# Linear attention and mixture of experts on eight cores: k's maximum and running bound in one VectorE pass that also copies scaled k to SBUF

**Trace summary.** One profiled execution on the slowest core, in us unless ns is written; L12 is line 12 of the kernel. 1 busy time (PEld: TensorE's weight loads), 2 busy tenths in 40 slices (PEclk: granted clock), 3 DMA queues, 4 the chain that ended last, 5 costly groups with the idle time before them and its releaser, 6 DMA issues.

```text
span 426.4 us, 10997 instructions; the slowest of 8 cores (423.6 to 426.4 us)
## 1 busy us (share of the span) xinstructions
PE 395.1 (93%) x2729; PEld 260.0 (61%) x2729; DVE 388.2 (91%) x1499; ACT 341.3 (80%) x1074; POOL 360.2 (84%) x572
## 2 busy tenths in 40 slices
PE   5997798799999999999999999999999999989982
PEld 4665576666666666666666666666666555545420
DVE  4369799999999999999999999999899999888877
ACT  3456865579999898999988999998888878977983
POOL 6458554749999999999998999998889888989984
PEclk9599999999999999999999999999999999999997
DMA  6612111000111111111111011000000000010011
GB/s 147 112 54 73 51 30 47 27 1 19 36 49 52 49 52 52 52 49 52 52 50 50 4 50 52 28 25 27 27 26 27 26 26 27 25 52 25 27 49 49
DMA packets 11185, 18.40 MB, mean 43 GB/s; under 512 B 1267, under 2 KB 3059, under 8 KB 11124
## 3 DMA queue, kind: packets, MB, share of 16 engines
q1 hardware_dynamic: 10980, 17.51, 13.4%
q10 hardware_dynamic: 144, 0.20, 0.1%
HBM read 9.31 MB, written 8.39 MB: 42 GB/s over the span
## 4 chain that ended last, share of the span: by engine, by line
PE 67%; DVE 12%; issue 7%; ACT 7%; POOL 3%; DMA 2%; SPq 1%; DVEq 0%; ACTq 0%; POOLq 0%
PE pq L464 10%; PE px L510 10%; PE px L512 9%; PE px L511 9%; PE t L376 7%; PE t L427 5%; DVE acc L1057 4%; ACT prod L652 3%; PE t L382 2%; DVE st L901 1%; PE pk L413 1%; PE pq L399 1%; PE pq L401 1%; PE pq L400 1%; PE pk L415 1%
## 5 line engine op out<-in xcount | busy, mean ns | idle before, releaser
L652 ACT ACTIVATE prod<-px,gate 128x128 f32<-128x128 f32 x512 | 149.4, 399 | 13.5 <-PE px L512 12.3
L1057 DVE SCALAR_TENSOR_TENSOR acc<-px,gate,acc 128x128 f32<-128x128 f32 x312 | 105.5, 338 | 1.8
L510 PE MATMUL px<-we_h,x2h 128*128 128x512 f16 x256 | 96.9, 378 | 5.5 <-DVE acc L1057 3.0
L512 PE MATMUL px<-we_h,x2l 128*128 128x512 f16 x256 | 97.0, 379 | 0.0
L511 PE MATMUL px<-we_l,x2h 128*128 128x512 f16 x256 | 96.9, 379 | 0.0
L803 POOL TENSOR_TENSOR prod<-prod 128x1280 f32<-128x1280 f32 (+1 forms) x31 | 86.2, 2779 | 4.6 <-ACT prod L652 4.6
L751 POOL TENSOR_SCALAR xn<-xa,nmean,rs 128x128 f32<-128x128 f32 x128 | 55.8, 452 | 21.9 <-ACT rs L606 21.9
L768 POOL TENSOR_SCALAR xn<-x,nmean,rs 128x128 f32<-128x128 f32 x128 | 55.9, 452 | 0.2 <-ACT rs L606 0.2
L464 PE MATMUL pq<-mix,qt 128*128 128x256 f32 x224 | 54.3, 385 | 0.0
L510 PEld LDWEIGHTS px<-we_h,x2h 128*128 128x128 f16 x256 | 24.8, 97 | 36.6 <-issue 27.2
L811 POOL TENSOR_TENSOR prod<-prod 128x640 f32<-128x640 f32 (+1 forms) x31 | 46.0, 1483 | 0.1
(11 more groups left out here) (168 smaller groups left out, 968.1 us busy)
## 6 DMA issues: line engine op xcount, KB each, us to landing
xa<-in_x SPq DMA_DIRECT2D x32, 256.0 KB, 2.6
out<-acc SPq DMA_DIRECT2D x31, 256.0 KB, 2.0
prod<-in_L_ffn_expert_w SPq DMA_DIRECT2D x1, 512.0 KB
out<-acc SPq DMA_DIRECT2D x2, 128.0 KB, 1.7
wq<-in_L_conv_w_qkv ACTq DMA_DIRECT2D x1, 192.0 KB, 4.0
wo<-in_L_conv_w_out SPq DMA_DIRECT2D x1, 64.0 KB, 4.8
bo<-in_L_conv_b_out SPq DMA_DIRECT2D x1, 64.0 KB, 6.4
ln_s<-in_L_conv_ln_scale SPq DMA_DIRECT2D x1, 64.0 KB, 7.4
```

Source lines behind the costliest of these rows:

```text
L510: mm(bank, hi, we_h[:, w], start=True, stop=False)
L512: mm(bank, lo, we_h[:, w], start=False, stop=True).then_inc(S["exps" if half else "expv"], 1)
L652: last = af(prod[:, m % 2, e, tile_of(t)], unit_bank(m, 2 * t + 1)[:, e * P:(e + 1) * P], ACT.Copy, scale=gate[:, m % 2, t, HALF + e:HALF ...
L1057: v.scalar_tensor_tensor(out=a, in0=unit_bank(m, 2 * t)[:, e * P:(e + 1) * P], scalar=gate[:, m % 2, t, e:e + 1], in1=x2[:, m % X2, tile_o ...
```

**Timings so far.**

| | before |
|---|---|
| median of 3 runs | 428.03 us (427.84 to 428.36) |
| profiled execution: span of the slowest core | 426.4 us (8 cores: 423.6 to 426.4) |
| TensorE busy | 395.1 us, 93% |
| VectorE busy | 388.2 us, 91% |
| GpSimd busy | 360.2 us, 84% |
| ScalarE busy | 341.3 us, 80% |
| TensorE in the chain that ended last | 67% |
| VectorE in the chain that ended last | 12% |

**Task.**

```python
# x: (32, 64, 64, 128); per image 4096 tokens of 128 channels
h = layernorm(x)
q, k, v = split(h @ w_qkv)            # 4 heads of 32 channels
q = softmax(q, over the 32 channels of a head) / sqrt(32)
k = softmax(k, over the 4096 tokens of the image)
context = k^T (v / 4096)              # per head 32x32
x = x + layernorm(q @ context @ w_out + b_out) * ln_scale
t = layernorm(x)
p = softmax(t @ router_w + router_b)  # 8 experts, the best 2 kept, renormalised
x = x + sum over the 2 of p_e * (t @ expert_w[e] + expert_b[e])
```

**Patch.** One `tensor_scalar` with an accumulator takes the place of the reduction and of the single-column operation. It reads k from PSUM, multiplies by the negative scale, writes the product to a new SBUF tile `kneg` (two buffers of 128x512), and accumulates the minimum, starting from the bound of the block before, or from a large constant at an image's first block. ScalarE's exponential reads `kneg` with scale -1 in place of PSUM. TensorE's next projection of k into the bank waits for this pass alone. The new pass also waits for the exponential of the block before the last, which read its buffer. In every phase's order for VectorE the two entries `kmax` and `bound` become one, `bound`; in most phases, the main one among them, it stands where `kmax` stood.

```diff
+LARGEST = 3.0e38
...
-        dve=("x2.0 x2.1 cm x2.2 qsum kmax x2.3 r2 st1.0 st2.0 st2.1 st1.1 lo1 qmax lo2 st3.0 rk st3.1 bound top qr qsub "
+        dve=("x2.0 x2.1 cm x2.2 qsum bound x2.3 r2 st1.0 st2.0 st2.1 st1.1 lo1 qmax lo2 st3.0 rk st3.1 top qr qsub "
             "topi csum prepare mix oh"),
...
-            "weigh.2.2 rk topi weigh.2.3 weigh.3.0 kmax weigh.3.1 oh weigh.3.2 bound weigh.3.3 finish.1 cm"),
+            "weigh.2.2 rk topi weigh.2.3 weigh.3.0 bound weigh.3.1 oh weigh.3.2 weigh.3.3 finish.1 cm"),
...
-        kmax, bound, shrink = sb("kmax", [P, 2]), sb("bound", [P, 4]), sb("shrink", [P, 2])
+        bound, shrink = sb("bound", [P, 4]), sb("shrink", [P, 2])
         ket, ke = sb("ket", [P, 2, T * P]), sb("ke", [P, 2, T * P])
+        kneg = sb("kneg", [P, 2, T * P])
...
-                take(k_bank(m), (S["kmax"], m + 1), (S["kexp"], m + 1))
+                take(k_bank(m), (S["bound"], m + 1))
...
-                af(ket[:, m % 2, :], k_ps(m), ACT.Exp, bias=bound[:, m % 4:m % 4 + 1], scale=sigma[:, SG_Q:SG_Q + 1]).then_inc(S["kexp"], 1)
+                af(ket[:, m % 2, :], kneg[:, m % 2, :], ACT.Exp, bias=bound[:, m % 4:m % 4 + 1], scale=-1.0).then_inc(S["kexp"], 1)
...
-            def max_k(m):
+            def bound_k(m):
+
                 dve.wait_ge(S["kt"], m + 1)
-                at_least(dve, S["bound"], m - 1)
-                v.tensor_reduce(kmax[:, m % 2:m % 2 + 1], k_ps(m), op=ALU.max, axis=AX_X).then_inc(S["kmax"], 1)
-
-            def bound_k(m):
-
-                dve.wait_ge(S["kmax"], m + 1)
-                at_least(dve, S["kexp"], m - 3)
+                at_least(dve, S["kexp"], m - 1)
                 at_least(dve, S["shrink"], m - 2)
-                new, old, largest = bound[:, m % 4:m % 4 + 1], bound[:, (m - 1) % 4:(m - 1) % 4 + 1], kmax[:, m % 2:m % 2 + 1]
-                if m % G == 0:
-                    v.tensor_scalar(new, largest, sigma[:, SG_K:SG_K + 1], None, ALU.mult).then_inc(S["bound"], 1)
+                if m % G:
+                    dve.wait_ge(S["bound"], m)
+                    start = bound[:, (m - 1) % 4:(m - 1) % 4 + 1]
                 else:
-                    dve.wait_ge(S["bound"], m)
-                    v.scalar_tensor_tensor(out=new, in0=largest, scalar=sigma[:, SG_K:SG_K + 1], in1=old,
-                                           op0=ALU.mult, op1=ALU.min).then_inc(S["bound"], 1)
+                    start = LARGEST
+                v.tensor_scalar(kneg[:, m % 2, :], k_ps(m), sigma[:, SG_K:SG_K + 1], start, ALU.mult, ALU.min,
+                                accum_out=bound[:, m % 4:m % 4 + 1]).then_inc(S["bound"], 1)
```

More of the change, by code:

```diff
@@ L44 @@
     st1=0, xn1=1, x1t=1, hi1=1, lo1=1, q=8, kt=2, qmax=8, qsub=8, qexp=9, qsum=9, qr=9, qn=10, qt=10, qtc=10,
-    kmax=2, bound=2, kexp=3, shrink=3, ket=3, ke=3, ctx=3, csum=3, rk=3, cn=3, cturn=3, cnt=3, cv=3, cm=3, mixp=4, mix=4,
+    bound=2, kexp=3, shrink=3, ket=3, ke=3, ctx=3, csum=3, rk=3, cn=3, cturn=3, cnt=3, cv=3, cm=3, mixp=4, mix=4,
     o=11, st3=11, x2=12, st2=12, xn2=13, x2t=13, hi2=13, sub2=13, lo2=13, rout=13, top=13,
@@ L71 @@
         pool=("prepare xn1"),
-        dve=("st1.0 st1.1 kmax prepare bound lo1"),
+        dve=("st1.0 st1.1 bound prepare lo1"),
     ),
@@ L77 @@
         pool=("xn1 prepare"),
-        dve=("rk st1.0 st1.1 mix prepare kmax bound lo1 csum cm"),
+        dve=("rk st1.0 st1.1 mix prepare bound lo1 csum cm"),
     ),
@@ L83 @@
         pool=("xn1 prepare"),
-        dve=("st1.0 st1.1 prepare mix rk kmax qmax bound qsub csum cm lo1"),
+        dve=("st1.0 st1.1 prepare mix rk bound qmax qsub csum cm lo1"),
     ),
@@ L89 @@
         pool=("prepare xn1"),
-        dve=("st1.0 rk st1.1 prepare qmax kmax qsub bound cm lo1 qsum csum mix qr"),
+        dve=("st1.0 rk st1.1 prepare qmax bound qsub cm lo1 qsum csum mix qr"),
     ),
@@ L95 @@
         pool=("xn1 qn prepare"),
-        dve=("st1.0 lo1 st1.1 qmax mix kmax csum rk qsum bound cm qr qsub prepare"),
+        dve=("st1.0 lo1 st1.1 qmax mix bound csum rk qsum cm qr qsub prepare"),
     ),
@@ L101 @@
         pool=("xn1 prepare qn"),
-        dve=("st1.0 lo1 cm prepare qmax mix rk qsum st1.1 qr kmax bound st3.0 st3.1 qsub csum"),
+        dve=("st1.0 lo1 cm prepare qmax mix rk qsum st1.1 qr bound st3.0 st3.1 qsub csum"),
     ),
@@ L107 @@
         pool=("prepare qn xn1"),
-        dve=("rk st1.0 x2.0 x2.1 qmax x2.2 x2.3 prepare st1.1 st2.0 qsum st2.1 qr mix lo1 st3.0 st3.1 qsub cm kmax csum "
-            "bound"),
+        dve=("rk st1.0 x2.0 x2.1 qmax x2.2 x2.3 prepare st1.1 st2.0 qsum st2.1 qr mix lo1 st3.0 st3.1 qsub cm bound csum "
+            ""),
     ),
@@ L114 @@
         pool=("qn xn1 xn2 gap prepare"),
-        dve=("st1.0 x2.0 qmax x2.1 x2.2 rk x2.3 qsum st2.0 kmax st1.1 bound st2.1 lo1 lo2 st3.0 st3.1 top qr cm topi qsub "
+        dve=("st1.0 x2.0 qmax x2.1 x2.2 rk x2.3 qsum st2.0 bound st1.1 st2.1 lo1 lo2 st3.0 st3.1 top qr cm topi qsub "
             "prepare oh mix csum"),
@@ L258, in metaformer_kernel @@
             st1 st2 st3 lnv rs nmean xn1 x1t hi1 lo1 q qmax qsub qexp qsum qr
-            kt kmax bound shrink kexp ket ke ctx csum rk cn cturn cnt cv cm mixp mix
+            kt bound shrink kexp ket ke ctx csum rk cn cturn cnt cv cm mixp mix
             qn qt qtc o x2 xn2 x2t hi2 sub2 lo2 rout top gap topi oh e2 e2p r2 gb gc gate
@@ L1077, in _ @@
             run_slots("dve", dict(prepare=prepare, finish=finish, st1=stats1, st2=stats2, st3=stats3, x2=residual_sum, lo1=split1,
-                                  qmax=max_q, qsub=subtract_qmax, qsum=sum_q, qr=invert_qsum, kmax=max_k, bound=bound_k, csum=sum_context,
+                                  qmax=max_q, qsub=subtract_qmax, qsum=sum_q, qr=invert_qsum, bound=bound_k, csum=sum_context,
                                   rk=invert_ksum, cm=mask_context, mix=finish_mix, lo2=split2, top=gates_top,
```

**Estimate beforehand.** It took TensorE to bound the full stretch and VectorE to be nearly full before it, from 50 to 81 us. 40% of 2.5 us shed there gives 1.0 us: 428.0 - 1.0 = 427.0 us, range 425.2 to 429.0.

**Outcome.** New time over old: 1.0028, so close to no change.

| | before | after |
|---|---|---|
| median of 20 runs each | 428.02 us (427.59 to 428.57) | 429.00 us (428.38 to 430.44) |
| profiled execution, slowest core | 426.4 us | 428.2 us (cores: 425.3 to 428.2) |
| a full slot of the main phase, profiled, median | 11.40 us | 11.53 us |

The changed kernel is slower: the ratio of the times is 1.0028, with a 95% interval of 1.0020 to 1.0036. That is 1.2 us at the ratio and 1.0 us between the medians.

A forecast was written before the change was run, and what follows sets the result against it.

The forecast's parts named there:

- VectorE's work is not what ends last in the full stretch: From 104 to 300 us TensorE is busy 195.98 of 196 us, VectorE 194.03; work taken from VectorE buys little.
- The prediction's way to a slower kernel: An accumulating pass of 1.3 us, not 0.7, adds 2.7 us over 17 full blocks: about 431 us; chance of slower 0.20.
- the new pass takes 0.70 us: New PSUM-to-SBUF pass put at 0.70 us from a 0.667 us subtraction; VectorE sheds about 2.5 us up to 81 us.
- 1.0 us of this lies on the path that sets the end: In the early blocks, 40% of VectorE's 2.5 us counts; the rest overlaps waits for TensorE and ScalarE.
- The wait of the k projection for the exponential: In the early blocks, TensorE's 1.4 us wait ahead of the next k projection falls away, PSUM being free after the pass.
- the exponential costs the same from SBUF: ScalarE's exponential of k, median 0.884 us from PSUM, should cost the same from SBUF.

**Why the prediction was wrong.**

The prediction was 427.0 us, 1.0 us less than before; the kernel took 429.00 us, 1.0 us more.

The main cause: the new pass was put, in VectorE's order of the main phase, between the last `weigh` and the one-hot comparison `oh`, for which TensorE waits before it may start the next slot. From the pass's start to `oh` it is 0.72 us, where the reduction that it replaces took 0.59. The comparison sits in a loop of waits that was already closed before the change: TensorE's weight load for the next slot's first step started 0.12 us after `oh` ended, in both kernels. The median full slot (the steady work on one block) went from 11.40 to 11.53 us. Two of the 15 full slots, which take 11.8 us in both kernels, did not grow; over all 15 the loss is 1.5 us, and the four slots after them add 0.15. With `oh` merely moved ahead of the pass, the slot was 11.37 us and the time 427.02 us, 0.25% below the kernel before (0.11% to 0.38%). With the order kept and only the wait for `oh` removed, by putting the expert indices in SBUF instead of PSUM, the slot was 11.37 us as well. In the kernel before, with `oh` moved behind both k operations, the slot grew to 11.78 us and the time to 433.97 us.

**That VectorE's work is not what ends last in the full stretch, so that work taken from it buys little.** This step failed. It compared the sums of busy time of the engines (TensorE 195.98 of 196 us, VectorE 194.03) and took the fuller one as the limit. The limit was also a path through both, and a path is lengthened by work put inside it even when the engine's sum falls. The chain of waits went through TensorE's matmuls back to back because it jumped from row to row of an engine whose rows hide gaps of 0.1 us. The prediction's way to a slower kernel asked for a pass of 1.3 us, since it also counted sums; 0.13 us more ahead of `oh` was enough.

**That the new pass takes 0.70 us, so that about 2.5 us of VectorE's time goes in the first ten blocks.** The term was mis-sized, by a factor of two. The pass has two rows, 0.81 us and 0.095 us for reading out the accumulator, and holds the next instruction back by 0.72 us. The removed pair held it back by 0.59 and 0.28 us, since durations overlap: their sum of 1.03 us in rows was 0.87 us of the engine's time. So VectorE sheds 0.15 us in a full slot. In the first 13 blocks, counted the same way up to the start of the next instruction, the pairs took 11.0 to 11.2 us and the passes 9.9: 0.09 us a block, where the sum had 0.25. The Trainium skill (VectorE: DVE Perf Modes, "Two Vector instructions with no wait between them") says that an operation that also writes out its accumulator is two instructions. The trace agrees: the line of the pass has 25 rows of 0.81 us and 25 of 0.095 us.

**That 1.0 us of this lies on the path that sets the end.** The direction was right, the size was not: 58.1 us before and 57.7 us after, from the k projection of block 3 to the first expert product, so 0.35 us. The wait of the k projection for the exponential, 1.4 us up to 81 us, did go. Which part of the 0.35 us comes from it and which from VectorE was not tested.

**That the exponential costs the same from SBUF.** It became a little faster, median 0.884 to 0.812 us. ScalarE was not the limit, so this gave nothing.

**What was left out: the clock.** In the profiled execution of the changed kernel one core's granted clock fell to half for 3.4 us right behind a lull of TensorE at 49 to 52 us, and that core lost 1.3 us. In 9 of 20 runs, this one among them, a core has the mean granted clock that goes with it. The 11 runs without it have a median of 428.64 us, so it accounts for 0.4 us of the median of 429.00, on top of the loop. With that lull filled by seven matmuls whose results nobody reads, no core of five runs showed it, though the filling itself cost 0.9 us and the time was 430.25 us. That the lull is the cause is likely, not shown: the other seven cores had it too and kept their clock.

**What stays open.** The gain of 0.35 us, the loss of 1.65 us and the 0.4 us of the clock add up to 1.7 us. The median slowest core is 1.45 us later (425.8 us in 21 other runs of the kernel before, 427.25 after); what happens ahead of block 3's k projection differs by more than 1 us from core to core and hides the rest. The timed runs differ by 1.0 us. The time outside the slowest core's span went from 2.3 us to 1.8 us; no run tells why.

**What to carry to other kernels.**

Where two engines are both full in a steady loop, don't ask which sum is larger. Trace the waits around one period and mark what each in-order queue must finish before it releases the other engine. Put the release (here a 0.2 us comparison that frees a PSUM bank) ahead of long work that nobody waits for soon. Here that gave 427.02 us with the same instructions. A fused operation that is cheaper in total can still lose if it is longer than the first of the two that it replaces, and stands where that one stood. Measure the rate of a "fully busy" TensorE by the starts of the same instruction one period apart.

**What the runs showed of the hardware.**

- A single-column VectorE operation placed directly behind the reduction whose result it reads started 0.72 us after the reduction's start; an unrelated one in that place started after 0.59 us. With the comparison for which TensorE waits moved behind both, a slot of the kernel before took 11.78 us, against 11.40.
- A pass over 128x512 from PSUM to SBUF that also accumulates the minimum took 0.81 us and held back the next instruction by 0.72 us; its accumulator read, a row of its own of 0.095 us, started together with the next instruction in the full slots. A maximum over the same bank took 0.68 us and held back the next instruction by 0.59 us.
- The comparison of 128x64 took 0.20 to 0.24 us with its indices in PSUM and 0.21 to 0.63 us with both inputs in SBUF. The Trainium skill (SBUF — State Buffer, "Who interferes with whom") says that a VectorE instruction with two SBUF inputs contends with a GpSimd instruction that reads SBUF; the spread agrees with it, but no run here separates GpSimd's part.
- TensorE's granted clock fell to half (1.2 GHz) for 3.4 us on a core whose matmuls, from 42.5 us to the fall at 52.5 us, never started more than 1.03 us apart; right before the fall TensorE had waited three times, for the context's normalising, copying and masking. Seven cores with the same gaps kept the full clock.
